# Attention output projection issued before the next tile's attention inputs, and one layer-norm product moved to ScalarE

**Trace summary.** The page is one execution under the profiler, slowest core; times in us unless marked ns, Lnnn a source line. Parts: engine busy times, 40 slices in busy tenths (PEclk is TensorE's granted clock), DMA queues, the critical chain, the costliest instruction groups (busy, mean ns, idle before and its releaser), DMA issues.

```text
span 3822.1 us, 25100 instructions; the slowest of 8 cores (3811.8 to 3822.1 us)
## 1 busy us (share of the span) xinstructions
PE 1823.5 (48%) x7192; PEld 774.1 (20%) x7192; DVE 1571.5 (41%) x3754; ACT 764.9 (20%) x1222; POOL 6.5 (0%) x11
## 2 busy tenths in 40 slices
PE   2445454454544545454444545454454545454544
PEld 0212122121221212121212212122121222121221
DVE  1533444334444343443344433444444444334443
ACT  1122112121221222112211222112122211221221
POOL 0000000000000000000000000000000000000000
PEclk9777767677777777676776777677677777777777
DMA  9000000000000000000000000000000000000000
GB/s 165 8 11 11 9 2 11 11 11 11 1 11 11 11 11 0 12 11 11 11 2 10 11 11 11 8 4 11 11 11 11 1 11 11 12 11 11 0 6 11
DMA packets 18212, 49.97 MB, mean 13 GB/s; under 512 B 2593, under 2 KB 2722, under 8 KB 18082
## 3 DMA queue, kind: packets, MB, share of 16 engines
q0 software_dynamic: 7280, 14.68, 2.5%
q1 hardware_dynamic: 6194, 16.92, 1.3%
q10 hardware_dynamic: 4608, 16.78, 1.1%
HBM read 46.27 MB, written 16.78 MB: 16 GB/s over the span
## 4 chain that ended last, share of the span: by engine, by line
PE 47%; DVE 25%; ACT 14%; issue 9%; DVEq 3%; DMA 1%; ACTq 1%; POOL 0%; POOLq 0%
PE p L366 20%; PE p L368 19%; DVE xr L342 3%; PE p L309 3%; ACT junk L246 3%; PE p L493 2%; DVE s1F L253 2%; DVE R L426 2%; PE p L490 2%; DVE dbuf L337 2%; DVE xk L342 2%; ACT zfF L320 2%; ACT ka_fm L417 2%; DVE z_tmF L286 1%; DMA fwvt_s<-fwvt 1%
## 5 line engine op out<-in xcount | busy, mean ns | idle before, releaser
L366 PE MATMUL p<-fwrt_s,xr 128*128 128x512 bf16 x512 | 272.0, 531 | 313.0 <-DVE xr L342 313.0
L366 PE MATMUL p<-fwvt_s,ka_fm 128*128 128x512 bf16 x512 | 262.2, 512 | 309.4 <-ACT ka_fm L417 309.4
L309 PE MATMUL p<-idb_s,z_tmF 128*128 128x128 bf16 x512 | 64.8, 307 | 528.0 <-DVE z_tmF L286 528.0
L246 ACT ACTIVATE junk<-R 128x1024 bf16<-128x1024 f32 x96 | 101.5, 1057 | 835.5 <-DVE R L426 561.1
L368 PE MATMUL p<-fwrt_s,xr 128*128 128x512 bf16 x512 | 268.0, 523 | 0.0
L368 PE MATMUL p<-fwvt_s,ka_fm 128*128 128x512 bf16 x512 | 255.5, 499 | 0.0
L366 PE MATMUL p<-fwkt_s,xk 128*128 128x512 bf16 x512 | 193.8, 378 | 91.6 <-ACT esig L387 91.6
L366 PE MATMUL p<-wot_s,gfm 128*128 128x512 bf16 x256 | 133.7, 522 | 167.1 <-ACT gfm L543 167.1
L423 DVE TENSOR_TENSOR u_sb<-recbF,p 128x512 f32<-128x512 f32 x64 | 44.0, 688 | 403.4 <-PE p L368 403.4
L366 PE MATMUL p<-wkt_s,xk 128*128 128x512 bf16 x256 | 133.4, 521 | 159.7 <-DVE xk L342 159.7
L368 PE MATMUL p<-fwkt_s,xk 128*128 128x512 bf16 x512 | 193.9, 379 | 0.0
(11 more groups left out here) (114 smaller groups left out, 3226.3 us busy)
## 6 DMA issues: line engine op xcount, KB each, us to landing
R<-x SPq DMA_DIRECT2D x32, 512.0 KB, 3.2
out<-R ACTq DMA_DIRECT2D x32, 512.0 KB, 2.6
fwrt_s<-fwrt POOLq DMA_DIRECT2D x1, 2048.0 KB, 19.7
fwkt_s<-fwkt POOLq DMA_DIRECT2D x1, 2048.0 KB, 37.5
fwvt_s<-fwvt POOLq DMA_DIRECT2D x1, 2048.0 KB, 49.0
wkt_s<-wkt POOLq DMA_DIRECT2D x1, 2048.0 KB, 61.4
wvt_s<-wvt POOLq DMA_DIRECT2D x1, 2048.0 KB, 72.9
wrt_s<-wrt POOLq DMA_DIRECT2D x1, 2048.0 KB, 84.8
```

The source lines that it names most:

```text
L246: return s_.activation(junk[:], R[:], AF.Square, accum_out=L["s2"][:])
L309: last = t.transpose(p0bank[:, cc * 128:(cc + 1) * 128], src[:, cc * 128:(cc + 1) * 128], idb[:])
L366: t.matmul(pa[:], lhsbuf[:, cc * 128:(cc + 1) * 128], wv[:, cc, 0:512], start=st, stop=sp)
```

**Old kernel.**

| quantity | value |
|---|---|
| median of 3 runs | 3825.32 us (3824.96 to 3829.73) |
| profiled execution, its time and its span | 3823.61 us, 3822.1 us |
| busy share: TensorE matmul, VectorE, ScalarE | 48%, 41%, 20% |
| shares of the chain that ended last: TensorE, VectorE, ScalarE | 47%, 25%, 14% |
| granted TensorE clock, mean of core 4 | 0.735 of full speed |
| negmib product on VectorE, one instruction | 0.21 us |
| invb (Exp) on ScalarE, one instruction | 0.20 us, issued 0.28 us after lnvb |

**Reference program.**

```python
x = x + 0.5 * ffn(layernorm(x));  x = x + attn(layernorm(x));  x = x + 0.5 * ffn(layernorm(x))
def ffn(x):
    xr = mu_r * x + (1 - mu_r) * x_prev;  xk = mu_k * x + (1 - mu_k) * x_prev
    return sigmoid(xr @ W_r.T) * (relu(xk @ W_k.T) ** 2 @ W_v.T)
def attn(x):
    k, v = mix_k(x) @ Wk.T, mix_v(x) @ Wv.T;  r = sigmoid(mix_r(x) @ Wr.T)
    return (r * wkv(k, v, time_decay, time_first)) @ Wo.T   # 16 heads, state carried from token to token
def layernorm(x): return (x - mean(x)) / sqrt(var(x) + 1e-5)
```

**Patch.** In the loop, attn_d(i) is emitted ahead of attn_a(i+1) rather than behind it. In the layer norm, the mean is computed negated, and the product of the inverse deviation and the negated mean is made on ScalarE, behind the Exp, instead of on VectorE ahead of the normalisation. A branch for a precomputed sum, which no call takes, is gone.

```diff
         def v12(v):
-            if s1_ev is None:
-                v.reduce_sum(L["s1"][:], R[:], axis=AX.X)
-                v.drain()
-                v.tensor_scalar(L["meanb"][:], L["s1"][:], 1.0 / C, None,
-                                ALU.mult)
-            else:
...
+            v.reduce_sum(L["s1"][:], R[:], axis=AX.X)
+            v.drain()
+            v.tensor_scalar(L["meanb"][:], L["s1"][:], -1.0 / C, None,
+                            ALU.mult)
...
             s_.activation(L["lnvb"][:], L["varb"][:], AF.Ln)
             s_.drain()
-            return s_.activation(L["invb"][:], L["lnvb"][:], AF.Exp,
-                                 scale=-0.5)
+            s_.activation(L["invb"][:], L["lnvb"][:], AF.Exp, scale=-0.5)
+            s_.drain()
+            return s_.mul(L["negmib"][:], L["invb"][:], L["meanb"][:])
...
         def v3(v):
-            v.tensor_scalar(L["negmib"][:], L["invb"][:], L["meanb"][:], -1.0,
-                            ALU.mult, ALU.mult)
-            v.drain()
             return v.tensor_scalar(z_tm[slot][:], R[:], L["invb"][:],
                                    L["negmib"][:], ALU.mult, ALU.add)
...
                 rF1[i + 1] = ffn_b(i + 1, Rb[(i + 1) % 3], *st_f1[i + 1],
                                    nslot="A")
+            rA = attn_d(i, Rb[i % 3], evg)
             if i + 1 < n_tiles:
                 st_a[i + 1] = attn_a(i + 1, Rb[(i + 1) % 3],
                                      r_ev=rF1[i + 1], s1_ev=None)
-            rA = attn_d(i, Rb[i % 3], evg)
             st_f2 = ffn_a(i, Rb[i % 3], "F2", r_ev=rA, s1_ev=None)
```

More of the change, by code:

```diff
@@ L251, in v12 @@
         def v12(v):
-            if s1_ev is None:
-                v.reduce_sum(L["s1"][:], R[:], axis=AX.X)
-                v.drain()
-                v.tensor_scalar(L["meanb"][:], L["s1"][:], 1.0 / C, None,
-                                ALU.mult)
-            else:
-                v.tensor_scalar(L["s1"][:], L["s1"][:], L["s1b"][:], None,
-                                ALU.add)
-                v.drain()
-                v.tensor_scalar(L["meanb"][:], L["s1"][:], 1.0 / C, None,
-                                ALU.mult)
+            v.reduce_sum(L["s1"][:], R[:], axis=AX.X)
+            v.drain()
+            v.tensor_scalar(L["meanb"][:], L["s1"][:], -1.0 / C, None,
+                            ALU.mult)
             v.tensor_scalar(L["varb"][:], L["s2"][:], 1.0 / C, None, ALU.mult)
```

**Effect.** The edit saved 3.6% of the run time.

| | before | after |
|---|---|---|
| median, us | 3828.26 (10 runs, 3823.64 to 3850.68) | 3694.67 (8 runs, 3691.94 to 3705.14) |
| profiled execution, span of its slowest core, us | 3822.1 | 3695.3 |
| busy share of TensorE, VectorE, ScalarE | 48%, 41%, 20% | 48%, 42%, 21% |
| granted TensorE clock of that core | 0.735 | 0.713 |

The change made the kernel faster: ratio 0.9643, 95% interval 0.9623 to 0.9663, about 134 us.

What follows compares the result with a forecast made beforehand. It took the kernel as bound by a serial chain through engines running in program order, TensorE busy 48%. Gains of 5.0 us a tile over 31 tiles (155 us) and 2 us from the norms gave 3668 us, range 3615 to 3740.

Steps and rivals of the forecast that it cites:

- The wait removed: Second FFN's norm waits only for ScalarE to finish the gate: 2083.1 instead of 2089.18, 6.1 us gained in the tile read.
- The price of the new place: Attention norm's sum stands behind the output projection's residual adds on VectorE, so the attention stage slips 3.7 us.
- The clock of the projection: Moved output projection: sixteen matmuls estimated at 3.8 us, as `fwkt` stays at the fast 378 ns across 1.4 us gaps.
- the clock of the other projections: Matmuls of the other projections: no term in the sum; a loss appeared only in the strongest way to slower.
- the prediction's way to slower: Output projection entirely slow, about 2 us gained a tile; later attention projections lose 3.4 us; near 3870 us; slower 0.04.
- The norm's product: Layer norm's 1-element-wide product moved to ScalarE: one 0.2 us instruction swapped for another, 2 us gained over 96 norms.

**Why the prediction was right.**

The prediction was 3668 us in a range of 3615 to 3740, faster; the kernel took 3694.67 us, against 3828.26 before. The main cause is the place of the output projection in the order. Before, that projection, its eviction and its residual add stood alone between the attention gate and the second FFN's norm. After, the norm starts when ScalarE is done with the gate: from the gate's last instruction to the norm's sum it is 2.26 us on average instead of 10.94, 8.68 us less a tile. With the order changed alone the kernel took 3679.1 us, under the full change, so the order is the whole gain. That the faster clock of the moved projection is not the main cause was shown in the old order: with 22 extra matmuls a tile that keep the clock up for it, the kernel took 3808.08 us against 3823.55 beside it, about 15 us of the 134.

**The wait removed was sized rightly.** The prediction let the second FFN's norm start 6.1 us earlier although the attention stage ahead of it slipped 3.7 us. That is 6.1 + 3.7 = 9.8 us less waiting in the tile that it read, less 1.1 us because that tile's wait was longer than the mean: 8.7 us. Measured: 8.68. An average over all tiles beside the one tile that is read made this term good.

**The price of the new place was right in kind, and 0.9 us too high.** The prediction said that the attention norm's sum stands behind the residual adds on VectorE and slips 3.7 us. From the FFN's last product to that sum it is 6.87 us instead of 4.05, a slip of 2.82 us. From the last value matmul's end (1979.18 + 0.38 = 1979.56) the first output matmul came after 2.1 us, not 2.7, since the transposes ahead of it run at the fast clock too (0.61 us for eight, not 1.0), and the two adds took 1.20 us, not 1.4. That such a price reaches the end was shown by issuing the projection's matmuls twice in the new order: the norm's sum came 3.45 us later, the tile took 3.40 us more, and the kernel 3802.04 us. That a smaller price would arrive in full too is not shown. So the two waits together gave 8.68 - 2.82 = 5.86 us a tile where 5.0 were predicted.

**The clock of the projection was right.** It was forecast at the fast level because another projection keeps it across an idle gap of 1.4 us. One matmul of it took 384 ns on average, after 522 before; the gap ahead of it is 53.6 / 32 = 1.7 us.

**The step that failed is what the sum left out: the clock of the other projections.** The sum took them as unchanged; only the prediction's way to slower had a loss of clock, 3.4 us a tile in the attention's projections and together with a slow output projection. The stages of a tile that hold them took 55.13 us instead of 53.85, and the 1.28 us take back about 40 us over 31 tiles. That such a loss needs neither the new order nor the new norm is shown by the old kernel with the extra matmuls: 1.92 us won at the output projection, 1.24 us lost in the other projections. It is also no plain exchange. Taken one by one, a tile before took either about 116.0 us (157 of 240 on all cores) or about 119.5 us (83). In 79 of the long tiles 14 of the 16 output matmuls were slow, in the short ones 6 or 7; yet the other projections were slower in the long tiles too, 54.86 us against 53.20. After the change most tiles took about 112.6 us; no output matmul is slow in them, and the other projections take 54.85 us, as in the long tiles before. What decides at which matmul of a later projection the clock rises, and what holds so many tiles at the same time, was not settled.

**The norm's product was taken with the wrong sign.** The prediction swapped one 0.2 us instruction for another and counted 2 us gained. On ScalarE the product takes 295 ns, while the Exp of the same shape takes 203:

```profile
L273 ACT ACTIVATE negmibF<-invbF,meanbF 128x1 f32<-128x1 f32 x64 | 18.9, 295 | 4.4
...
L271 ACT ACTIVATE invbF<-lnvbF 128x1 f32<-128x1 f32 x64 | 13.0, 203 | 4.5 <-issue 0.3
```

Those are groups of the changed kernel. The Exp has a constant scale; the product reads its scale from a tile, one value for each partition. The page "ScalarE: Activation LUTs" of the Trainium skill, section "What ACT_TABLE_LOAD costs", says that each such pointer operand adds about 93 ns; the trace agrees, with 295 - 203 = 92 ns. Each norm became about 0.05 us longer, 0.13 us a tile or 4 us in all. With the norm changed alone the interval of the ratio (0.9986 to 1.0066) includes 1, but the median over the cores of the profiled execution was 3825.5 us instead of 3816.8. In the new order the norm change costs about 10 us on typical cores (a median of 3684.8 us over cores 4 to 7, against 3674.5 with the order changed alone). By the averages half of that is the norms' own length, 10.15 us a tile against 9.99, and half the other projections, 55.13 us against 54.99. But the tiles of about 112.6 us are no longer with it, 112.64 us against 112.65, although their norms are 0.18 us longer: their other projections are 0.14 us shorter. The cost lies in the longer tiles, 24 of 120 on cores 4 to 7 against 1 of 240 without it. Why the norm change makes some tiles long is open.

The averages sum to the result: -8.68 + 2.82 + 0.13 + 1.28 = -4.45 us a tile, and the whole tile went from 116.55 to 112.12 us. That the prediction's 5.0 us a tile came so near is partly luck: the price that it put 0.9 us too high and the 1.28 us of lost clock that it left out partly cancel.

**What to carry to other kernels.**

On engines that work in the order of emission, a block that is emitted late can be the only thing between two stages: look for a stage that waits for it alone, and for an earlier idle gap in which its inputs are ready. Price the new place by what stands directly behind the block on each engine, here the next norm's sum behind the residual adds, and count that price in full.

When TensorE is busy half the time and its clock changes level several times a tile, a projection that gets faster by its place may make others slower, so sum the matmul time of all projections, not of the one that moved. Look at single tiles besides the average: here most tiles of a kernel took one of two times, and many kept theirs when a wait in them became 1.4 us shorter or their norms 0.2 us longer.

**What the runs showed of the hardware.**

In the old order, 22 extra matmuls a tile in idle time held the fast level for the sixteen that followed (378 ns each instead of 522), but only a third of the gain stayed on average. The stages that lost it were the same as after the change: the second FFN's value projection with its handovers went from 7.30 to 7.78 us (7.95 after the change), and the stretch from the last `krelu`, the ReLU behind the first FFN's key projection, to the state epilogue from 5.18 to 5.72 us (5.71). In the kernel before these stages had nearly that length already in the tiles of about 119.5 us, 8.08 and 5.63 us, against 6.81 and 4.88 us in the tiles of about 116.0 us.

With the extra matmuls 144 of 240 tiles still took about 116.0 us, the time of the shorter tiles before, though the wait for the second FFN's norm was 1.4 us shorter in them; the gain of about 15 us came from the longer tiles, which took 116.9 to 118.3 us instead of about 119.5.
